# Routing and experts of each layer in one block, with the shared expert in 16 steps

## What was changed

The block `route` is gone, and its work is done in `experts`. The shared expert runs over 16 parts of 256 tokens with three stages of PSUM and of the buffers `SS` and `HS`, in unrolled code. VectorE first finds choice 0's experts, then takes the shared product of part 0, and then places choice 0; the products of parts 1 and 2 and the addition of part 0 stand behind that. In layer 1 choice 1's experts are found behind part 6 and placed behind part 8. GpSimd waits for the positions of each choice, and TensorE waits for each choice's tile experts. PSUM columns 3072 and up hold the counts.

```diff
@@ -967,97 +967,12 @@
             logits(UNITS - 1)
 
 
-def route(nc, sb, ps, sem, k, layer, choices):
-
-    OH = [sb(f"OH{c}", [P, NE, NT]) for c in range(choices)]
...
 FLOW = 8
 RING = NT
 GROUPS = NT // FLOW
+PARTS = 2 * UNITS
+STAGES = 3
+SECOND_BEST, SECOND_COUNT, SECOND_PLACE = 6, 6, 8
 
 
...
-    SS = sb("SS", [P, SLOTS, 2, 512])
-    HS = sb("HS", [P, SLOTS, 2, 512])
+    SS = sb("SS", [P, STAGES, 2, T])
+    HS = sb("HS", [P, STAGES, 2, T])
...
+    def stage(u, a=0, z=1024):
+        return ps[:, 1024 * (u % STAGES) + a:1024 * (u % STAGES) + z]
+
+    def counts(c, a=0, z=512):
+        return ps[:, 3072 + 512 * c + a:3072 + 512 * c + z]
...
             for c in range(choices):
+                pool.wait_ge(s_pos, c + 1)
                 for n in range(NT):
                     send(c, n)
...
+            rlink = Links(dve, s_rlink)
+            rev = k.c("eight").unsqueeze(2).broadcast_to((P, NE, NT))
+
+            def best(c):
+                if c:
+                    rlink(nc.vector.scalar_tensor_tensor(k.LOG[:], OH[c - 1][:], -BIG, k.LOG[:], ALU.mult, ALU.add))
+                nc.vector.tensor_reduce(MX[c][:], k.LOG[:].rearrange("p e n -> p n e"), AX_X, ALU.max).then_inc(s_mx, 1)
+                dve.wait_ge(s_mx, c + 1)
+                rlink(nc.vector.tensor_tensor(EQ[:], k.LOG[:], MX[c][:].unsqueeze(1).broadcast_to((P, NE, NT)), ALU.is_equal))
+                rlink(nc.vector.tensor_tensor(EQ[:], EQ[:], rev, ALU.mult))
+                rlink(nc.vector.tensor_reduce(FI[:], EQ[:].rearrange("p e n -> p n e"), AX_X, ALU.max))
+                nc.vector.tensor_tensor(OH[c][:], rev, FI[:].unsqueeze(1).broadcast_to((P, NE, NT)),
+                                        ALU.is_equal).then_inc(s_oh, 1)
+
+            def gate(c):
                 nc.vector.tensor_copy(ZS[c][:].bitcast(U32)[:, :, D], k.TID[:, 0:NT])
-            for n in range(2):
-                scaled(0, n)
-            for j in range(turns):
-                for p in slots:
-                    dve.wait_ge(s_si[p], j + 1)
-                    nc.vector.tensor_tensor(HS[:, p], SS[:, p], ps[:, 2048 * p + 1024:2048 * p + 2048].rearrange(
-                        "p (c t) -> p c t", c=2), ALU.mult).then_inc(s_h[p], 1)
-                    if 2 * j + 2 + p < chunks:
-                        scaled(0, 2 * j + 2 + p)
-                for p in slots:
-                    dve.wait_ge(s_dn[p], j + 1)
-                    t = 4 * (turns * p + j)
-                    nc.vector.scalar_tensor_tensor(
-                        ACC[:, t:t + 4, :], X[:, t:t + 4, :], 2.0 if layer == 0 else 1.0,
-                        ps[:, 2048 * p:2048 * p + 512].rearrange("p (t d) -> p t d", d=D), ALU.mult,
-                        ALU.add).then_inc(s_acc[p], 1)
-                    if choices > 1:
-                        scaled(1, 2 * j + p)
+                dve.wait_ge(s_sig, c + 1)
+                rlink(nc.vector.tensor_scalar(k.GATE[:, c], k.GATE[:, c], 0.5, 0.5, ALU.mult, ALU.add))
+
+            def place(c):
+                dve.wait_ge(s_cnt, c + 1)
+                dve.wait_ge(s_oh, c + 1)
+                within = counts(c, 0, 256).rearrange("p (e n) -> p e n", e=NE)
+                total = counts(c, 256, 512)
+                flat = CI[:].rearrange("p e n -> p (e n)")
+                rlink(nc.vector.tensor_tensor_scan(flat, k.c("ones2"), total, 0.0, ALU.mult, ALU.add))
...
+                rlink(nc.vector.tensor_reduce(POS1[:], CI[:].rearrange("p e n -> p n e"), AX_X, ALU.add))
+                nc.vector.tensor_copy(k.POS[:, c], POS1[:]).then_inc(s_pos, 1)
+
+            def tile_experts(c):
+                rlink(nc.vector.tensor_tensor(TE[:], START[0:1, 1:NE].unsqueeze(1).broadcast_to((1, TILES, NE - 1)),
+                                              k.c("tile")[0:1].unsqueeze(2).broadcast_to((1, TILES, NE - 1)), ALU.is_le))
+                rlink(nc.vector.tensor_reduce(TEF[:], TE[:], AX_X, ALU.add))
+
+                rlink(nc.vector.tensor_tensor(TEF[:], TEF[:], k.c("octal")[0:1], ALU.mult))
+                rlink(nc.vector.tensor_reduce(TED[:], TEF[:].rearrange("p (n i) -> p n i", i=FLOW), AX_X, ALU.add))
+                nc.vector.tensor_copy(k.TEX[:, c], TED[:]).then_inc(s_tex, 1)
+
+            def hidden(u):
+                dve.wait_ge(s_si, u + 1)
+                if u >= STAGES:
+                    dve.wait_ge(s_dn, u - STAGES + 1)
+                nc.vector.tensor_tensor(HS[:, u % STAGES], SS[:, u % STAGES],
+                                        stage(u, 512, 1024).rearrange("p (c t) -> p c t", c=2), ALU.mult).then_inc(s_h, 1)
+
+            def accumulated(u):
+                dve.wait_ge(s_dn, u + 1)
+                nc.vector.scalar_tensor_tensor(
+                    ACC[:, 2 * u:2 * u + 2, :], X[:, 2 * u:2 * u + 2, :], 2.0 if layer == 0 else 1.0,
+                    stage(u, 0, 256).rearrange("p (t d) -> p t d", d=D), ALU.mult, ALU.add).then_inc(s_acc, 1)
+
+            best(0)
+            gate(0)
+            scaled(0, 0)
+            hidden(0)
+            place(0)
+            tile_experts(0)
+            for u in range(1, PARTS):
+                hidden(u)
+                if u >= 2:
+                    accumulated(u - 2)
+                if u < chunks:
+                    scaled(0, u)
+                if choices > 1 and u == SECOND_BEST:
+                    best(1)
+                if choices > 1 and u == SECOND_PLACE:
+                    gate(1)
+                    place(1)
+                    tile_experts(1)
+                if choices > 1 and u >= SECOND_PLACE:
+                    scaled(1, u - SECOND_PLACE)
+            for u in range(PARTS - 2, PARTS):
+                accumulated(u)
 
...
         @block.scalar
         def _(act):
-            with act.Fori(0, turns) as j:
-                for p in slots:
-                    act.wait_ge(s_gu[p], j + 1)
-                    act.wait_ge(s_h[p], j + 1)
-                    nc.scalar.activation(SS[:, p], ps[:, 2048 * p:2048 * p + 1024].rearrange("p (c t) -> p c t", c=2),
-                                         ACT.Silu).then_inc(s_si[p], 1)
+            def gate(c):
+                act.wait_ge(s_mx, c + 1)
+                nc.scalar.activation(k.GATE[:, c], MX[c][:], ACT.Tanh, scale=0.5).then_inc(s_sig, 1)
+
+            gate(0)
+            for u in range(PARTS):
+                act.wait_ge(s_gu, u + 1)
+                if u >= STAGES:
+                    act.wait_ge(s_h, u - STAGES + 1)
+                nc.scalar.activation(SS[:, u % STAGES], stage(u, 0, 512).rearrange("p (c t) -> p c t", c=2),
+                                     ACT.Silu).then_inc(s_si, 1)
+                if choices > 1 and u == SECOND_BEST:
+                    gate(1)
...
             pe.wait_ge(k.s_w[layer], 32)
-            ahead(pe, s_h + s_acc)
-            with pe.Fori(0, turns) as j:
-                for p in slots:
-                    pe.wait_ge(s_acc[p], j + 1)
-                    for i in range(4):
-                        last = nc.tensor.matmul(ps[:, 2048 * p + 512 * i:2048 * p + 512 * i + 512],
-                                                W1[:, NE, i * P:i * P + P],
-                                                k.XNT[:, bass.ds((turns * p + j) * 512, 512)], start=True, stop=True)
-                    last.then_inc(s_gu[p], 1)
-                for p in slots:
-                    pe.wait_ge(s_h[p], j + 2)
-                    for t in range(4):
-                        for f in range(2):
-                            last = nc.tensor.matmul(ps[:, 2048 * p + P * t:2048 * p + P * t + P],
-                                                    HS[:, p, f, P * t:P * t + P], WD[:, NE, f], start=(f == 0),
-                                                    stop=(f == 1))
-                    last.then_inc(s_dn[p], 1)
-
-            for p in slots:
-                pe.wait_ge(s_acc[p], turns + 1)
+
+            def gate_up(u):
+                if u >= STAGES:
+                    pe.wait_ge(s_acc, u - STAGES + 1)
+                for i in range(4):
+                    last = nc.tensor.matmul(stage(u, T * i, T * i + T), W1[:, NE, i * P:i * P + P],
+                                            k.XNT[:, T * u:T * u + T], start=True, stop=True)
+                last.then_inc(s_gu, 1)
+
+            def down(u):
+                pe.wait_ge(s_h, u + 1)
+                for t in range(2):
+                    for f in range(2):
+                        last = nc.tensor.matmul(stage(u, P * t, P * t + P), HS[:, u % STAGES, f, P * t:P * t + P],
+                                                WD[:, NE, f], start=(f == 0), stop=(f == 1))
+                last.then_inc(s_dn, 1)
+
+            def count(c):
+                pe.wait_ge(s_oh, c + 1)
+                oh = OH[c][:].rearrange("p e n -> p (e n)")
+                nc.tensor.matmul(counts(c, 0, 256), k.c("ahead"), oh, start=True, stop=True)
```

(79 more changed lines are left out.)

## What the kernel has to compute

```python
def layer_ffn(x, norm, experts, shared, top_k):       # x: 4096 tokens x 128
    xf = norm(x)                                      # layer 0 only; layer 1 takes x
    logits = xf @ router                              # 8 experts
    for e in top_k_of(logits):                        # 1 in layer 0, 2 in layer 1
        xe = xf * sigmoid(logits[e])
        out += (silu(xe @ gate[e]) * (xe @ up[e])) @ down[e]      # 128 -> 256 -> 128
    out += (silu(xf @ sh_gate) * (xf @ sh_up)) @ sh_down
    return out
x = layernorm(x + _L0_ffn_ref(x, ...))    # which itself adds x to the experts' sum
x = layernorm(x + _L1_ffn_ref(x, ...))
```

## The kernel as it stood

| what | value |
|---|---|
| time, median of 3 runs | 1139.07 us (1137.31 to 1139.59) |
| the profiled execution's own time | 1138.07 us |
| span in the trace | 1136.3 us |
| PE / DVE / ACT / POOL busy | 79% / 64% / 42% / 42% |
| layer 0: last logits copied (L938) | 384.53 us |
| layer 0: shared expert's last addition ends (L1197) | 447.69 us |
| layer 0: first and last row send of GpSimd begin (L1150) | 398.79 and 440.36 us |
| layer 1: last logits copied (L938) | 888.55 us |
| layer 1: first shared matmul begins (L1282) | 910.68 us |
| layer 1: shared expert's last addition ends (L1197) | 959.69 us |
| layer 1: first, 32nd and 64th row send begin (L1150) | 910.86, 951.39 and 993.33 us |

### Its profile

How to read it: one execution, slowest core, us unless ns; L and a number is a source line. 1 busy time by engine, 2 the same in 40 slices (tenths; PEclk the granted TensorE clock), 3 DMA queues, 4 the chain that set the end, 5 groups by cost and what they waited for, 6 DMA issues and landing times. The chain is left out here.

```text
span 1136.3 us, 24040 instructions
## 1 busy us (share of the span) xinstructions
PE 899.0 (79%) x8184; PEld 653.0 (57%) x8185; DVE 728.2 (64%) x1923; ACT 482.7 (42%) x1052; POOL 481.5 (42%) x665
## 2 busy tenths in 40 slices
PE   1689999999986598992557888888887498999950
PEld 1667888878864555661335555555556355666740
DVE  6358898889875534554476777777741644555545
ACT  0345545555521122442643666666663022344414
POOL 3102222112222073454434676666421077777653
PEclk9889999999975589996685999999997589999985
DMA  7060000000000012213344332223100012333515
GB/s 285 0 280 1 1 0 0 0 0 0 0 0 1 0 58 59 75 59 95 46 148 96 61 54 51 51 54 59 32 3 1 0 45 73 99 94 91 158 41 144
DMA packets 62373, 65.84 MB, mean 58 GB/s; under 512 B 12160, under 2 KB 54016, under 8 KB 61248
## 3 DMA queue, kind: packets, MB, share of 16 engines
q1 hardware_dynamic: 49504, 44.59, 14.6%
q0 software_dynamic: 12800, 20.31, 6.4%
HBM read 27.61 MB, written 24.23 MB: 46 GB/s over the span
## 5 line engine op out<-in xcount | busy, mean ns | idle before, releaser
L1675 DVE TENSOR_REDUCE attention_MXA<-ps 128x4 f32<-128x1024 f32 x128 | 154.8, 1222 | 56.5 <-PE ps L1829 56.2
L1742 ACT ACTIVATE XNT<-ps 128x512 f32<-128x512 f32 x256 | 141.0, 596 | 80.6 <-PE ps L1832 79.2
L1156 POOL DMA_INDIRECT by_token<-experts_ZS,experts_ID x120 | 116.3, 969 | 76.1 <-DVE experts_ZS L1224 42.3
L1150 POOL DMA_INDIRECT sorted<-experts_ZS,POS x96 | 95.7, 996 | 106.2 <-DVE experts_ZS L1180 79.7
L1506 POOL DMA_DIRECT2D ROWS<-QK x184 | 103.7, 566 | 45.9 <-POOLq L1368 18.4
L1820 PE MATMUL ps<-ROWS 50*128 50x256 bf16 x512 | 106.3, 287 | 16.9 <-PEq L1368 12.2
L1309 PE MATMUL ps<-W,experts_XGT 128*128 x240 | 106.9, 598 | 0.0
L1824 PE MATMUL ps<-ROWS 53*128 53x256 bf16 x512 | 101.8, 276 | 1.6 <-DMA ROWS<-attention_MTA 0.8
L1260 ACT ACTIVATE experts_SG<-ps 128x256 f32<-128x256 f32 x120 | 46.1, 384 | 128.3 <-PE ps L1309 128.3
L1829 PE MATMUL ps<-SI,DL 64*128 64x64 bf16 x1024 | 98.5, 196 | 0.0
L1832 PE MATMUL ps<-SI,DL 64*128 64x64 bf16 x1024 | 94.2, 190 | 0.0
(11 more groups left out here) (299 smaller groups left out, 2195.7 us busy)
## 6 DMA issues: line engine op xcount, KB each, us to landing
sorted<-Z SPq DMA_DIRECT2D x3, 2580.0 KB, 15.2
experts_XG<-sorted SPq DMA_DIRECT2D x120, 64.5 KB, 2.3
ROWS<-QK SPq DMA_DIRECT2D x200, 32.0 KB
ROWS<-QK POOLq DMA_DIRECT2D x184, 32.0 KB, 3.3
W<-w SPq DMA_DIRECT2D x2, 2304.0 KB, 9.8
experts_ZS<-by_token SPq DMA_DIRECT2D x8, 512.0 KB, 6.6
WD<-wd SPq DMA_DIRECT2D x2, 1152.0 KB, 13.6
out<-X SPq DMA_DIRECT2D x4, 512.0 KB, 3.2
```

The lines of the kernel that those rows point to most:

```text
L1150: nc.gpsimd.indirect_dma_start(out=xs[c], out_offset=bass.IndirectOffsetOnAxis(ap=k.POS[:, c, n:n + 1], axis=0), in_=ZS[c][:, n], in_offse ...
L1156: nc.gpsimd.indirect_dma_start(out=ys[c], out_offset=bass.IndirectOffsetOnAxis(ap=ID[:, g:g + 1], axis=0), in_=OG[:, g % RING, 0:D], in_of ...
L1675: nc.vector.tensor_reduce(MX[:, p].rearrange("p t (b a) -> p b t a", b=2)[:, :, :, m], ps[:, 1024 * (m % 2):1024 * (m % 2) + 1024].rearran ...
L1742: nc.scalar.activation(PR[:, h // 4 % 2, other % 4], bank(1, h), ACT.Exp, scale=BASE[other % 2]).then_inc(s_ex, 1)
```

## A guess before measuring

The prediction took VectorE's routing, then the shared expert's closed loop through TensorE, silu, product and addition, as the bound where the change acts: 1139.07 - 5.0 saved + 3.0 for the clock = 1137.1 us, range 1132 to 1143.

## Measured

The kernel now needs 0.76% more time.

The changed kernel takes 1146.74 us (median of 6 runs, 1144.89 to 1148.1); the kernel before, run beside it, 1138.35 us. The ratio is 1.0076, with a 95% interval of 1.0058 to 1.0094: 8.4 us slower.

The account below looks back on a forecast made before the run.

Parts of the forecast that it names:

- TensorE starts earlier, and stalls for placing: Layer 0's shared expert: TensorE starts at about 385 us, not 398.69; the fourth part waits for placing until about 400.
- The loop, 3.42 us a part: Shared expert, both layers: matmuls, silu, product, addition and handing over take turns, 3.42 us a part; twelve loops take 41 us.
- Finding and placing choice 1 inside layer 1's loop, 7.0 us: Layer 1's shared expert: beyond layer 0's course, 1.3 us for finding and 5.7 us for placing choice 1.
- The clock: TensorE's pauses, one in layer 0, two in layer 1: about 2 us per clock fall, one and a half falls, 3 us.
- The sum: Routing and shared expert: 2.0 us saved in layer 0, 3.0 in layer 1, together 5.0, against 3.0 lost to TensorE's clock.
- The rival: Shared expert, both layers: clock falls in three pauses (6 us), 24 loops each 0.2 us longer (5 us): 1145 us; slower 0.22.

## Looking back

### Why the prediction was wrong

The prediction said 1137 us (1132 to 1143), a small gain; measured were 1146.74 us against 1138.35 (1138.93 beside the experiments), a loss of 8.4 us. The loop and the pauses that it described are the ones that ran. What failed are two sizes, the loop's length and the number of falls of TensorE's clock, both too small, and one fall of the clock in each layer had no term.

**The main cause.** The loss comes from the length of the loop in which the shared expert now runs, which costs more than the earlier start of TensorE saves. The shared expert runs in 16 parts through three stages of PSUM, and the gate and up of each part needs a stage whose addition VectorE does behind the product of the part just computed. Matmuls, silu, product and addition become one closed loop of 3.73 us a part, in which TensorE is idle for 0.85 us; before, 256 tokens took 2.82 us. With the routing put back into its own block and the 16 parts kept, the kernel took 1157.55 us, 18.6 us more than before and with the same 3.73 us a part. With TensorE's down matmuls one part behind in place of two, and the addition ahead of the product, the kernel took 1125.55 us, 21.2 us less than the changed one and 13.4 less than before, with 2.62 us a part. (Twelve loops shorter by 1.11 us are 13.3 of the 16.5 us by which layer 0's routing and shared expert got shorter; the rest was not taken apart, and holds a shorter pause and a fall of the clock that did not come.) The swap of addition and product alone gave 3.39 us a part and 1139.34 us.

**TensorE starts earlier, and stalls for placing.** Predicted for layer 0: its first shared matmul near 385 us, in place of 398.69, and that of the fourth part near 400, since VectorE frees no stage of PSUM before choice 0 is placed; and three pauses of TensorE of 4 to 6 us. Measured: 384.86 and 399.45, and pauses of 4.50, 4.76 and 5.98 us. Right.

**The loop, 3.42 us a part.** This is the step that failed most, by size. The prediction had the right waits in the loop, and added up 1.72 us of matmuls, 0.60 of silu, 0.66 of product, 0.42 of addition and 0.04 of handing over. (These make 3.44, not 3.42; and silu, product and addition are more than half of the 1.03, 1.23 and 0.70 us that they took for twice the tokens before.) Measured were 2.01, 0.61, 0.60, 0.42 and 0.09 us, 3.73 together, so nearly all of the miss is in the matmuls. They had been taken as half of what matmuls of 512 columns took in a stream, and in a stream that is right: the passes start 0.216 us apart, 1.73 us for eight. Behind a wait, however, the second pass starts 0.32 us after the first, 0.10 more, and silu starts only 0.42 us after the last pass (at 407.30 us, with the gate and up begun at 405.27 and the next matmuls at 407.10), 0.20 more than one step of the stream. With the down matmuls one part behind silu comes as late, 0.42 us after the last pass, but TensorE goes on with other matmuls meanwhile; in the closed loop these times are paid each round. The Trainium skill, "TensorE: Matmul & The Clock Gate", section "Step-by-step: what each phase is for", says that the last column still has to travel through the array after it has entered. The trace agrees: silu, which needs the last pass, starts 0.42 us after it where the passes stand 0.216 us apart; how much of that is the handing over, the trace does not tell. Twelve loops a layer at 0.31 us are 3.7 us a layer, 7.5 us in all.

**Finding and placing choice 1 inside layer 1's loop, 7.0 us.** Too large by 1.1 us: with the pauses filled, the twelve loops of layer 1 took 50.7 us against 44.8 in layer 0, so 5.9 us.

**The clock.** Predicted: 2 us for each fall of TensorE's clock in a pause, one and a half falls of three, 3 us. All three came. The size of one fall was near: the first loops behind the three pauses took 5.82, 5.57 and 5.67 us in place of 3.73, 5.9 us more together. Their number was not. With matmuls of no use in the three pauses the kernel took 1139.72 us, 7.0 us less, so the term was less than half of what was needed; where the 1.1 us beyond the 5.9 come from was not separated. The same page of the Trainium skill, section "What's actually happening", describes the clock as one of two levels, set by how busy TensorE has been of late. The trace agrees: the granted clock was 1.00 (2.4 GHz) while layer 0's loops ran, and 0.50 (1.2 GHz) behind the 4.5 us in which TensorE did nothing.

**A term that was missing.** The first 6 us of the experts ran at a mean clock of 0.72 in both layers, where before they ran at 1.00. The stretches behind the shared expert, in layer 0 up to layer 1's logits and in layer 1 up to the end, grew by 1.3 and 1.5 us; no run shows how much of that is this clock.

**The sum.** The prediction had routing and shared expert of both layers 2.0 us shorter together (5.0 saved, 3.0 lost to the clock); in the trace they are 7.2 us longer. Of these 9.2 us the loop accounts for 7.5, the falls for 2.9 and choice 1 for -1.1, 9.3 together.

**The rival.** The prediction's strongest way to slower was three falls and 0.2 us more in each loop, 1145 us; it gave slower a chance of 0.22. That is what happened, with 0.31 us in each loop. The loop's sum had no reserve, and each error in a loop of 24 rounds counts 24 times.

**Where the gain of the earlier start went.** It was real: with the 16 parts in both, the kernel with the routing beside the shared expert is 10.8 us faster than the one with the routing in a block of its own (1146.74 against 1157.55 us). The 16 parts with their loop cost 18.6 us, and so the change as a whole lost.

### What to carry to other kernels

Before cutting a stage into smaller parts, write down for the next part's first matmul which release it waits for, and follow that release back: if it comes from work behind the part just started, the engines take turns, and each hand-over and the time from the last matmul to its reader are paid in full. The order in each engine's queue can decide this with the number of buffers unchanged: here two orders changed, with the same three stages, were worth 21.2 us. And work put into the loop of another engine should leave TensorE something to do, since here each of the three pauses of 4.5 to 6 us was paid again in the clock behind it, about 2 us each.

### What was not expected of the hardware

- The clock was low at the start of the experts in all five kernels with 16 parts, in both layers (means of 0.50 to 0.77 over the first 6 us), and 1.00 in both layers of the kernel before. TensorE's idle time just ahead was nearly the same: 3.37 and 3.03 us before, 3.03 and 2.87 us after. In the kernel with the down matmuls one part behind and the addition first, TensorE worked on layer 1's last parts almost without a gap (2.62 us a part), idled for 2.87 us, and the clock was then 0.53. So neither the idle time alone nor the work ahead of it explains the fall; what does was not settled.
- In that same kernel a pause of 3.3 us in layer 0 left the clock at 1.00, while one of 3.5 us in layer 1 was followed by a gate and up of 3.23 us, and one of only 1.9 us, where choice 1's experts are found, by one of 3.14 us. At full clock a gate and up there takes 1.89 us.
- Smaller matmuls were not slower: 256 tokens took 2.62 us of TensorE in matmuls of 256 columns, against 2.82 us in matmuls of 512 columns, where TensorE waited once for 0.58 us in each turn of 11.29 us.
